# The sum of an adjacency matrix and its transpose: adding DMA transfers in place of transposes on TensorE

### What is the reference?

```python
# x: 2048 x 512 fp32, adj: 2048 x 2048 of 0 and 1 (density 1/256), 16 heads of 32
def gat(x, adj, W_seq, a1, a2, W_out, b_out):
    seq = (x @ W_seq).reshape(N, H, DH)
    score1 = einsum('nhd,d->hn', seq, a1); score2 = einsum('nhd,d->hn', seq, a2)
    scores = leaky_relu(score1[:, :, None] + score2[:, None, :], 0.2)
    scores = scores + (1.0 - adj)[None, :, :] * -65500.0
    attn = softmax(scores, axis=-1)
    hidden = einsum('hij,jhd->ihd', attn, seq).reshape(N, D_IN)
    return elu(hidden @ W_out + b_out)

def gcn(x, C2, A):                       # called with C2 = A = adj
    s = (A + A.T) * 0.5 + eye(N)
    dinv = sum(s, axis=1) ** -0.5        # 0 where the sum is not positive
    return (C2 @ (dinv[:, None] * s * dinv[None, :])) @ x

x = layernorm(x + gat(x, adj, W_seq, a1, a2, W_out, b_out))
x = layernorm(x + gcn(x, adj, adj))
```

### What does the change do?

`S8` is no longer made by transposes. GpSimd clears it, and when all of `adjT` is there, it issues 64 transfers, each of which reads 128 x 1024 fp32 (512 KB) of the transposed or of the plain adjacency from DRAM and adds it to the bytes in `S8`; each waits for the one before. After VectorE's masks for the last head, it waits for all of them, shifts the sums (0, 1, 2) left by 3 bits, which makes them fp8 codes, and adds the identity. The sign of `S_SCALE` turns with the coding. The fills move from VectorE to ScalarE, the shares of compares of the first two heads change (`NACT0`, `NACT1`), the order of work in the front changes, and the last output tile is multiplied, summed and stored in two halves.

```diff
-NACT0 = 7
+NACT0 = 3
-NACT1 = 14
+NACT1 = 15
-S_SCALE = -2.0 ** -5
+S_SCALE = 2.0 ** -5
...
# sync
-            sp.dma_start(S8[:, 0:KEPT, 3 * CH:], adjT[:, 0:KEPT, 3 * CH:]).then_inc(kept_ok, 16)
-            sp.wait_ge(near_ok, NB)
-            sp.dma_start(S8[:, KEPT:, :], adjT[:, KEPT:, :]).then_inc(kept_ok, 16)
...
# gpsimd
             times_a(pool, 0, wmul1)
+            pool.memset(S8[:, :, :].rearrange("p b n -> p (b n)").bitcast(fp32), 0.0).then_inc(s_zero, 1)
...
             pool.tensor_scalar(dinvs[:, :], dinv[:, :], 1.0 / S_SCALE, None, ALU.mult).then_inc(deg_ok, 1)
+
+            pool.wait_ge(near_ok, NB)
+            pool.wait_ge(s_zero, 1)
+            piece = 0
+            for side in (near_v, adj_v):
+                for b in range(NB):
+                    for c in range(2):
+                        at = slice(c * (N // 2), (c + 1) * (N // 2))
+                        if piece:
+                            pool.wait_ge(s_both, 16 * piece)
+                        pool.dma_start(S8[:, b, at], side[b][:, at], accum_op=ALU.add).then_inc(s_both, 16)
+                        piece += 1
...
# scalar
             near(15)
-            compare(1, 2, 0)
+            act.wait_ge(rows_in[0], 16 * RQ)
+            compare(1, 0, 0)
             seq_out(14)
-            compare(1, 3, 0)
             act.wait_ge(sums_mm, 4)
             act.activation(sums16, pb[SUM_BANK][:, :], ACT.Copy).then_inc(sums_ok, 1)
+            act.wait_ge(consts, 5)
+            for c in range(NG):
+                act.wait_ge(fill_mm, c + 1)
+                act.activation(fill[:, c, :], pb[S_BANK + c][:, :], ACT.Relu, bias=adj8[:, 0:1],
+                               scale=STEEP).then_inc(fill_ok, 1)
             seq_out(15)
-            for t in range(4, NACT0):
+            for t in range(1, NACT0):
                 compare(1, t, 0)
...
# vector
-            s_outs(0, 4)
...
-            whole_rows(0, 3)
-            s_outs(4, 16)
-            whole_rows(3, 6)
-            s_outs(16, NU)
-            whole_rows(6, NDVE0)
-            dve.wait_ge(s_ok, NU)
-            dve.wait_ge(kept_ok, 32)
-            empties(0)
+            whole_rows(0, NDVE0)
             filled(0)
             last_values()
             for c in range(1, NG):
-                empties(c)
                 filled(c)
...
-                    if s == S_AT and 1 <= h <= KEPT:
-                        s_pair(h - 1, 1 - k)
-                    if s == S_AT and h == KEPT + 1:
-                        s_corner(1 - k)
...
+            dve.wait_ge(s_both, 16 * 4 * NB)
+            for b in range(NB):
+                s = S8[:, b, :].bitcast(u32)
+                dve.tensor_scalar(s, s, 3, None, ALU.logical_shift_left).then_inc(s_code, 1)
+            diagonal = bass.AP(S8, 0, [[NB * N, P], [N + P, NB], [1, P]]).bitcast(fp8)
+            dve.wait_ge(s_code, NB)
+            dve.tensor_tensor(diagonal, diagonal, ident_s[:, :].unsqueeze(1).broadcast_to((P, NB, P)), ALU.add,
+                              saturate=False).then_inc(s_ok, 1)
             joined(0, H - 1)
...
-            scale_out(NB - 1)
+
+            def last_out(b):
...
+                for c in range(2):
+                    at = slice(c * (D // 2), (c + 1) * (D // 2))
+                    dve.wait_ge(p2_mm, n + 1 + c)
+                    dve.scalar_tensor_tensor(t[:, at], pb[bank_of(n + c)][:, at], full[:, b:b + 1], part[:, at],
+                                             ALU.mult, ALU.add).then_inc(p2_sum, 1)
...
# tensor
             add_rows(0, 4)
-            turns(0, 4)
             project(9, 0, KB)
+            project(10, 0, KB)
+            project(11, 0, KB)
             add_rows(4, 8)
-            turns(4, 8)
-            project(10, 0, KB)
-            turns(8, 16)
-            project(11, 0, KB)
             project(12, 0, KB)
+            project(13, 0, KB)
             add_rows(8, 12)
-            turns(16, 20)
-            project(13, 0, 2)
-            turns(20, 24)
-            project(13, 2, KB)
-            turns(24, 28)
-            project(14, 0, 2)
-            turns(28, 32)
-            project(14, 2, KB)
-            turns(32, NU)
+            project(14, 0, KB)
+            project(15, 0, 2)
             add_rows(12, NB)
-            project(15, 0, 2)
             pe.wait_ge(sums_ok, 1)
-            pe.wait_ge(s_ok, NU)
+            pe.wait_ge(seq_ok, FIRST)
...
-                    if g == 0 and 1 <= h <= KEPT:
-                        s_pair(h - 1, 1 - k)
-                    if g == 0 and h == KEPT + 1:
-                        s_corner(1 - k)
...
             pe.wait_ge(hT_ok, NB + 2)
+            pe.wait_ge(s_ok, 1)
             together(0, 3, S8, z16, 0)
```

More of the change, by code:

```diff
@@ L53, with build @@
 XCUTS = [0, 1, 2, 4, 8, 12, NB]
[L55 to L62, removed]
+def build(nc, x, x_turned, adj, adj_turned, w_seq, a1, a2, w_out, b_out, out):
     ctx = ExitStack()
@@ L103, in build @@
         mv = sb("mv", [P, 4, 2], fp32)
+        adj8 = sb("adj8", [P, 1], fp32)
         rstd = sb("rstd", [P, 4], fp32)
@@ L181, in build @@
         near_full = sem("near_full")
-        kept_ok = sem("kept_ok")
-        s_turned = sem("s_turned")
+        s_zero = sem("s_zero")
+        s_code = sem("s_code")
+        s_both = sem("s_both")
         s_ok = sem("s_ok")
@@ L248, in build @@
         block = ctx.enter_context(nc.Block())
+        adj_v = adj.rearrange("(b p) n -> b p n", p=P)
         near_v = adj_turned.rearrange("(b p) n -> b p n", p=P)
@@ L309, in _ @@
                 sp.dma_start(xres[:, b % 2, :], x_v[b]).then_inc(xres_in[b % 2], 16)
-            for b in range(NB):
+            for b in range(NB - 1):
                 sp.wait_ge(o_ok, b + 1)
                 sp.dma_start(out_v[b], o_sb[:, b % 2, :]).then_inc(out_done[b % 2], 16)
-            for k in range(2):
-                sp.wait_ge(out_done[k], 16 * NB // 2)
+            for c in range(2):
+                at = slice(c * (D // 2), (c + 1) * (D // 2))
+                sp.wait_ge(o_ok, NB + c)
+                sp.dma_start(out_v[NB - 1][:, at], o_sb[:, (NB - 1) % 2, at]).then_inc(out_done[(NB - 1) % 2], 16)
+            sp.wait_ge(out_done[0], 16 * (NB // 2))
+            sp.wait_ge(out_done[1], 16 * (NB // 2 + 1))
         @block.gpsimd
@@ L322, in _ @@
             pool.memset(ones8[:, :], 56.0).then_inc(consts, 1)
-            pool.wait_ge(consts, 1)
+            pool.memset(adj8[:, :], ADJ8).then_inc(consts, 1)
+            pool.wait_ge(consts, 5)
             pool.affine_select(out=ident[:, :], in_=ident[:, :], compare_op=ALU.not_equal, fill=1.0,
@@ L440, in _ @@
             near(10)
-            act.wait_ge(rows_in[0], 16 * RQ)
-            compare(1, 0, 0)
+            seq_out(11)
             near(11)
-            seq_out(11)
             near(12)
-            compare(1, 1, 0)
             seq_out(12)
@@ L545, in _ @@
                                   axis=AX.X, op=ALU.add).then_inc(wab_ok, 1)
-            dve.wait_ge(consts, 5)
+            dve.wait_ge(consts, 6)
             dve.tensor_copy(ident8[:, :], ident[:, :], saturate=False).then_inc(consts, 1)
@@ L549, in _ @@
             dve.tensor_copy(pick[:, :, :], ident[:, 0:P:2 * H].unsqueeze(2).broadcast_to((P, 4, P))).then_inc(consts, 1)
-            dve.wait_ge(consts, 8)
+            dve.wait_ge(consts, 9)
             def maximum():
@@ L581, in less_max @@
                 dve.tensor_scalar(Wt[:, :, 0, 0:H], Wt[:, :, 0, 0:H], 0.0, None, ALU.max).then_inc(e_in, 1)
[L583 to L589, removed]
             def own_compare(slot, t, h):
@@ L597, in cut @@
                 dve.tensor_tensor(m, m, adjT[:, t, :].bitcast(u32), ALU.bitwise_and).then_inc(masked, 1)
-            def s_outs(n0, n1):
-                for n in range(n0, n1):
-                    s_out(n)
             def whole_rows(t0, t1):
@@ L605, in whole_rows @@
                     own_compare(1, NACT0 + t, 0)
[L607 to L611, removed]
             def filled(c):
@@ L677, in _ @@
             dve.tensor_scalar(deg[:, :], deg[:, :], 0.5 / ADJ1, 1.0, ALU.mult, ALU.add).then_inc(deg_r, 1)
[L679 to L694, removed]
             def slot_step(slot, s, h, acts, cmps, nact=NACT):
@@ L912, in _ @@
                 stat(n, t)
-            scale_out(NB - 1)
+            def last_out(b):
+                n = NB + b
+                t, part = t1[:, n % 4, :], t2[:, n % 2, :]
+                dve.wait_ge(p2_low, n + 1)
+                dve.scalar_tensor_tensor(part, part, full[:, b:b + 1], x1[:, b, :], ALU.mult, ALU.add)\
+                   .then_inc(p2_part, 1)
+                scale_out(b - 1)
+                dve.wait_ge(p2_part, b + 1)
+                dve.wait_ge(mv_ok, n)
+                for c in range(2):
+                    at = slice(c * (D // 2), (c + 1) * (D // 2))
+                    dve.wait_ge(p2_mm, n + 1 + c)
+                    dve.scalar_tensor_tensor(t[:, at], pb[bank_of(n + c)][:, at], full[:, b:b + 1], part[:, at],
```

(39 more changed lines are left out.)

### What did one profiled run look like?

The page is one execution under the profiler, slowest core; times in us unless marked ns, Lnnn a source line. Parts: engine busy times, 40 slices in busy tenths (PEclk is TensorE's granted clock), DMA queues, the critical chain, the costliest instruction groups (busy, mean ns, idle before and its releaser), DMA issues.

```text
span 769.2 us, 24073 instructions
## 1 busy us (share of the span) xinstructions
PE 752.3 (98%) x11044; PEld 556.7 (72%) x11044; DVE 557.6 (72%) x816; ACT 456.6 (59%) x381; POOL 64.4 (8%) x119
## 2 busy tenths in 40 slices
PE   9999799999999999999999999999999999999996
PEld 4445599999999999999999998444444444444443
DVE  2268999999999999999999952699843332344433
ACT  0599799988898888988889841355421111100000
POOL 3043020000000000000000000233200000011011
PEclk9999899999999999999999999999999999999999
DMA  8796212111111111121111020122000000011111
GB/s 308 315 406 237 96 45 71 43 36 40 57 58 44 50 38 43 58 58 44 44 34 54 4 71 30 41 56 69 28 1 0 1 1 0 14 42 42 41 42 41
DMA packets 21731, 52.02 MB, mean 68 GB/s; under 512 B 2368, under 2 KB 3904, under 8 KB 19456
## 3 DMA queue, kind: packets, MB, share of 16 engines
q1 hardware_dynamic: 19840, 47.23, 17.9%
q10 hardware_dynamic: 1792, 3.28, 1.3%
HBM read 44.34 MB, written 4.33 MB: 63 GB/s over the span
## 4 chain that ended last, share of the span: by engine, by line
PE 88%; DVE 7%; ACT 2%; issue 1%; DMA 1%; ACTq 0%; POOLq 0%; POOL 0%; DVEq 0%
PE pb L1148 29%; PE pb L1095 23%; PE pb L1079 17%; PE pb L931 5%; PE pb L1100 4%; PE pb L1098 4%; PE pb L1118 2%; ACT adjT L383 1%; PE pb L949 1%; DVE seq L857 1%; DVE stats L832 1%; DVE rows L828 1%; DVE rows L844 1%; DVE rows L842 1%; DVE S L588 1%
## 5 line engine op out<-in xcount | busy, mean ns | idle before, releaser
L393 ACT ACTIVATE big<-rows,room 128x2048 int8<-128x2048 f32 x175 | 333.2, 1994 | 0.7 <-DMA rows<-a_rows 0.7
L1095 PE MATMUL pb<-room,big 128*128 128x132 f16 x3072 | 190.1, 220 | 0.0
L1095 PEld LDWEIGHTS pb<-room,big 128*128 128x128 fp8e4 x3072 | 180.7, 97 | 0.0
L597 DVE TENSOR_TENSOR big<-big,adjT 128x512 uint32<-128x512 uint32 x240 | 151.3, 681 | 0.4 <-ACT big L393 0.4
L1079 PE MATMUL pb<-room,adjT 128*128 128x66 f16 x4096 | 136.2, 196 | 1.5 <-issue 1.5
L1079 PEld LDWEIGHTS pb<-room,adjT 128*128 128x128 fp8e4 x4096 | 134.3, 99 | 1.6 <-issue 1.6
L1148 PE MATMUL pb<-big,S 128*128 128x512 f16 x512 | 110.7, 379 | 0.0
L1148 PE MATMUL pb<-big,adjT 128*128 128x512 f16 x512 | 110.7, 379 | 0.0
L592 DVE TENSOR_SCALAR big<-rows,negb 128x2048 uint8<-128x2048 f32 x81 | 103.2, 1280 | 0.0
L1148 PEld LDWEIGHTS pb<-big,S 128*128 128x128 fp8e4 x512 | 50.1, 98 | 60.7 <-issue 0.6
L1148 PEld LDWEIGHTS pb<-big,adjT 128*128 128x128 fp8e4 x512 | 50.1, 98 | 60.4
(11 more groups left out here) (122 smaller groups left out, 584.9 us busy)
## 6 DMA issues: line engine op xcount, KB each, us to landing
big<-in_adj_turned SPq DMA_DIRECT2D x16, 1024.0 KB, 7.9
rows<-a_rows SPq DMA_DIRECT2D x60, 256.0 KB, 3.2
room<-in_x SPq DMA_DIRECT2D x16, 256.0 KB, 2.6
out<-room SPq DMA_DIRECT2D x16, 256.0 KB, 2.0
seq<-in_x_turned SPq DMA_DIRECT2D x2, 1024.0 KB, 13.8
rows<-in_L_gnn_W_seq SPq DMA_DIRECT2D x4, 256.0 KB, 5.2
seq<-in_x_turned ACTq DMA_DIRECT2D x1, 1024.0 KB, 13.0
rows<-a_rows ACTq DMA_DIRECT2D x4, 256.0 KB, 6.8
```

What stands on the lines that cost most here:

```text
L393: act.activation(masks[:, slot, t, :].bitcast(i8), rows[:, 1 - slot, :], ACT.Relu, bias=steepb[:, t, bass.ds(h, 1)], scale=STEEP).then_inc ...
L597: dve.tensor_tensor(m, m, adjT[:, t, :].bitcast(u32), ALU.bitwise_and).then_inc(masked, 1)
L1095: last = pe.matmul(bank[:, i * IW:i * IW + GC], mask.bitcast(fp8), vals[:, k, jb, 0:GC], start=False, stop=(jb == NB - 1), skip_group_chec ...
```

### What were the times without the change?

| | |
|---|---|
| time, median of 3 runs | 771.42 us (770.82 to 771.6) |
| profiled execution, its own time | 771.01 us |
| its span in the profile | 769.2 us |
| TensorE (PE) busy | 752.3 us (98%) |
| VectorE (DVE) busy | 557.6 us (72%) |
| ScalarE (ACT) busy | 456.6 us (59%) |
| GpSimd (POOL) busy | 64.4 us (8%) |
| chain that ended last | PE 88%, DVE 7%, ACT 2% |

### What happened to the run time?

Run time went down by 0.57%.

Over 20 executions each the changed kernel took 770.01 us in the median (761.57 to 778.08), the kernel before 771.31 us (769.38 to 773.65). The ratio is 0.9943, 95% interval 0.9919 to 0.9967: some 4 us faster by the ratio and 1.3 us by the medians, not the 13 us forecast. The ratio leaves out executions more than 1.5% above the fastest of their kernel, which are 5 of the 20 of the changed kernel, whose spread is wide, and none of the kernel before. The profiled execution took 770.81 us, with a span of 768.9 us.

A forecast was written before the change was run, and what follows sets the result against it. TensorE's chain was taken to bound the front, full TensorE and VectorE the heads; 771.4 - 8 (front) - 5 (heads) - 1 (last tile) = 757.4, so 758 us, range 752 to 800, if the adding transfers end in time.

The forecast's parts named there:

- the 13 us forecast: Whole kernel: 8 us from the front, 5 from the heads and about 1 from the last tile, 771.4 to 758 us.
- The front's 8 us: Front, up to 100 us: turning, evictions and TensorE's wait for fills and values leave; 8 of 10.5 us kept as gain.
- The heads' 5 us: Heads: 112 turning matmuls at 41 ns (4.6 us) and their 28 evictions leave full TensorE and VectorE; 5 us gained.
- VectorE's 28 evictions: Heads: evictions of the turning matmuls, 0.68 us each, leave VectorE too; counted within the 5 us.
- I put a piece at 4.5 to 5.5 us: Adding transfers, near 97 to 450 us: price per piece, from 4.0 us interpolated for a plain 512 KB load; 5.3 us allowed.
- The sum is ready at 481 us, 797 us: Strongest slower case: 6 us a piece, VectorE stands, 12 us of shifts follow, hidden some 39 us late; slower given 0.38.
- what the transfers do to the heads: Heads: no cost was entered for the adding transfers running beside them; the only condition was that they end in time.
- The last tile's 1 us: End of the kernel: splitting the last output tile saves about 1 us.

### Why was the prediction wrong?

**The main cause.** The adding transfers were to cost nothing beside full engines; they cost nearly all that the change gains. With the 64 transfers left out, so that the sum is not computed, the kernel takes 752.64 us (0.9766 of before): front, heads and last tile give 18.6 us. The transfers take most of it back, in two ways. They hold TensorE up inside the heads, because its instructions come late (below): with all transfers but nobody on VectorE waiting for them, shifting or adding the identity, the kernel takes 763.39 us, some 10 us more than without transfers (759.4 against 749.5 us of profiled span, 1.7 us of which lie in the front, before the first transfer). And they end too late: VectorE, in program order, stands 26.05 us for the last of them ahead of the work that completes hidden, the heads' output. With wait and shifts the last division of hidden starts at 480.21 us, without them at 469.18. In time this costs 7 us in the median (770.59 against 763.39 us, of the executions that the ratios keep) and 9.5 us of profiled span (768.9 against 759.4); both kernels spread by over 10 us, and the intervals of their ratios, 0.9909 to 0.9992 and 0.9829 to 0.9962, overlap, so this second part is sure in the trace and rough in its size. What is left is 1.3 us by the medians and 4.4 us by the ratio.

**The direction was right, the forecast 13 us were not.** The prediction put 8 us on the front, 5 us on the heads and 1 us on the last tile, if the transfers end in time. The measured 770 us lies inside its range of 752 to 800 only because that range held both outcomes.

- The front's 8 us: 8.7 us in the profile (first head at 80.04 instead of 88.75 us), up to 11.2 in the variants with the same front. Right.
- The heads' 5 us: 4.4 us in the changed kernel, but as a difference of two terms. Without transfers the first head starts 11.2 us earlier than before and the last mask comes 19.6 us earlier, so the heads alone give 8.4 us; the transfers take 4 us of that back. Of the 8.4 us, 4.7 are what the prediction named, 116 small matmuls fewer at 41 ns each (it counted 112). Another 2.1 us are the clock, which it did not see: before, TensorE stands 4.30 us ahead of the first head, the clock granted from 87.4 to 94.2 us is 0.50, the level of 1.2 GHz, and the first 1000 matmuls of the heads take 42.35 us, against 40.21 us without transfers, where the clock is 1.00. The next 8000 matmuls take 325.3 us in both, so VectorE's 28 evictions, which the prediction named but did not price, gave nothing of their own: TensorE sets the pace of the heads. So the 5 us are right for the work taken away, and that the 4.4 us come so near to them is luck.
- "I put a piece at 4.5 to 5.5 us", against 5.3 that the time allowed: at that price the sum put VectorE's standing at nothing. This step failed: the mean piece took 5.67 us. From issue to issue, the 12 pieces beside which almost no other data moved (under 20 KB) took 5.2 us in the mean, within the range, and 64 of these would have ended near 436 us, as the last mask is cut (an estimate: 100.74 + 64 x 5.2). The other 51 took 5.8 us, up to 7.6. At 64 pieces in a row each 0.1 us is 6.4 us of end. The step took a price from single plain loads for a chain that shares its DMA engines for 360 us.
- "The sum is ready at 481 us, 797 us" was the strongest other side. The mechanism is what happened, at 463 us instead of 481 and with 8.0 us of shifts and identity instead of 12, and so it cost the gain and not more.
- A term was put at nothing, without a reason: what the transfers do to the heads. The prediction treated DMA as free beside full engines, and this step failed too. With the same bytes in 32 pieces of a whole tile nobody waits for the sum, and the kernel takes 791.79 us (1.0279): TensorE stands 30 us between 95 and 430 us, against 0.1 us without transfers. With two half pieces in flight the sum is complete near 300 us, and the kernel still takes 767.29 us (0.9934).
- The last tile's 1 us: from the last matmul to the end of the span it is 5.26 us instead of 5.79, so 0.5 us.

The stretch of low clock in the kernel before (busy us and count of PE, PEld, DVE, ACT, POOL, then granted clock, DMA share, GB/s):

```profile
87.40:94.20 6.80, 5.45 (x98) 5.48 (x99) 6.64 (x7) 6.80 (x4) 0.00 (x0) 0.50 0.23 88
```

**By which path the transfers hold TensorE up.** The profile calls the standing "issue": no engine, semaphore or data transfer. The rows of scores aren't it: the longest wait for one was 1.3 us of ScalarE, once, with whole tiles. It is TensorE's own instructions. They come in packets of 16 KB, one to 256 matmuls and weight loads, which the profile counts on the same 16 DMA engines; of these the adding transfers hold 42% between 100 and 430 us. The Trainium skill ("Runtime: NRT & Kernel Launch", "Instruction fetch mechanics") says that instructions are fetched in blocks of 16 KiB by a DMA queue of their own, at a cost that is mostly hidden. The size of the packets agrees; hidden it was before (TensorE stood 0.04 us in 95 to 430). With transfers it is not: all 61 times that TensorE stood there for more than 0.1 us, in six profiled executions, it went on 1.2 to 1.6 us after such a packet had ended. The packets are not slower (1.0 us each with and without transfers), they start later: with two half pieces in flight 2.2 us after the block before was begun while the transfers run, 0.3 us once they have ended, and without any transfers 0.4.

**What stays open** is what holds the start of such a packet back: no run tells a place in a queue from a busy DMA engine, and none changes the packets alone; the coincidence of all 61 is what shows the path.

The wide spread fits a chain whose pace hangs on other traffic: 761.57 to 778.08 us, against 751.31 to 754.53 with the transfers left out. The granted clock of the whole execution goes with it, 0.995 or 0.996 in the five shortest of the 20 and 0.982 to 0.991 in the five longest, as it would if TensorE stood longer for hidden in the long ones. But without VectorE's wait four executions still spread from 757.30 to 767.88 us, so the end of the chain can't be all of it. That the spread comes from the pieces was not measured execution by execution.

### What carries over to other kernels?

Work taken off two full engines and given to the DMA engines isn't free: look how long a transfer holds the DMA engines, and not only its bytes, and ask what else uses them. Here the loading of TensorE's instructions did, and the transfers that were longest cost most: whole tiles made the kernel 2.8% slower than before. A chain of n transfers, one after the other, must be priced as it runs beside the kernel's own traffic, with its end against the first engine that waits for it in program order. A wait put ahead of urgent work costs that work: with the wait for the transfers and the shifts moved behind hidden, hidden was complete 12.9 us earlier, though the time, 765.01 us, is not clearly shorter than the changed kernel's.

### What did the runs show of the hardware that was not expected?

- An adding transfer that reads 128 x 1024 fp32 and adds to bytes costs as much as all 16 DMA engines for 2.4 us: its queue takes 20.2% of 768.9 us for 64 pieces. Whole tiles take 4.4 us each (17.7% of 790.9 us for 32), so this part goes with the size. Plain loads are cheaper: 45.39 MB took 16.8% in the same trace. The 8.39 MB that the profile lists for the adding queue are those written; 33.6 MB are read for them (64 x 512 KB), so for each MB read an adding transfer takes 1.6 times as much of the engines.

```profile
q0 software_dynamic: 9216, 8.39, 20.2%
q1 hardware_dynamic: 18288, 45.39, 16.8%
```

- The Trainium skill ("DMA: Bandwidth & Descriptors", "Anatomy of one DMA — SWDGE (gpsimd) path") fits a transfer by 2.0 us plus bytes over 436 GB/s, which for the 512 KB read would be 3.2 us, an estimate. This case's adding pieces took 5.67 us in the mean; the measurement decides.
- TensorE, without a data dependence on these transfers, stood up to 3.4 us at a time beside pieces of 1024 KB, each time until 1.2 to 1.6 us after a packet of its instructions had ended. The Trainium skill ("SBUF — State Buffer", "Who interferes with whom") says that DMA never contends with a compute engine. That is about SBUF ports, and no run here tests those; but these runs show that DMA load can slow a compute engine all the same, through its instructions.
